# A four-layer graph network: the weight products of layer 0 put in front of its two propagations

### What does this kernel compute?

```python
def layer0(X, S):                       # X is 2048 x 512, S is 2048 x 2048
    S = S + eye(n); R = S / S.sum(axis=1, keepdims=True)
    Z = 0; Xf, Xa = X, X
    for s in range(2):
        A = adj_from_feats(Xa, W1, W2, W3)   # softmax of (Xa W1) W2 (Xa W3)^T, kept to its top 0.9 of mass
        Xf = R @ Xf
        Xa = A @ Xa
        Z = Z + (Xf @ U1s[s] + Xa @ U2s[s])
    Y = X + Z
    return layernorm(Y) * gamma + beta
# layer 1: adj @ (x @ weight) + bias
```

### What was edited?

By associativity `R (R h) U11 + (R h) U10 = R (R V + h U10)` with `V = h U11`, and `A2 Xa1 U21 = A2 W` with `W = Xa1 U21`. `stage_head` forms V and h U10 beside the first norm, and the queries and keys of step 0 there too, from tiles in SBUF; `stage_first` forms B = R V + h U10 and Xa1 = A1 h; `stage_second` forms the queries and keys, then W and Y0 = h + Xa1 U20, and then Y = Y0 + R B + A2 W; `stage_finish` reads Y and keeps the norms and the support. The ranking of the adjacency's rows moves to layer 1. The old output stage stays in the branch that is taken where a search must be done again.

```diff
+def stage_head(nc, m, x_view):
...
+            @block.scalar
+            def _(act):
...
+                for t in range(T):
+                    b = t % 2
+                    act.wait_ge(norm.done, t + 1)
+                    wait(act, turner.low, t - 1)
+                    norm.relu(act, h[:, b], x[:, t % 4], b).then_inc(made, 1)
+                    act.wait_ge(made, t + 1)
+                    wait(act, stored["nat"][b], 16 * (t // 2))
+                    turner.scalar_high(act, t, b, h[:, b])
+                    if t:
+                        highs(t - 1)
+                    wait(act, hu_ready, t - 1)
+                    wait(act, k_ready, t - 1)
+                    wait(act, stored["turned"][b], 16 * (t // 2))
+                    turner.scalar_copy(act, t, b)
+                    if t:
+                        takes(t - 1)
+                highs(T - 1)
+                takes(T - 1)
+
+            @block.tensor
+            def _(pe):
+                def values(t):
+                    b = t % 2
+                    wait(pe, v_low, t - 1)
+                    product(pe, ps_v[:, b], turner.pairs(b, m.u11)).then_inc(v_ready, 1)
+                    pe.wait_ge(q_low, t + 1)
+                    pe.matmul(ps_q[:, 0, P:2 * P], m.w2[:, 0, 0], qs[:, b], start=True, stop=False)
+                    pe.matmul(ps_q[:, 0, P:2 * P], m.w2[:, 1, 0], qs[:, b], start=False, stop=True).then_inc(p_ready, 1)
+                    wait(pe, hu_made, t - 1)
+                    product(pe, ps_u[:, b], turner.pairs(b, m.u10)).then_inc(hu_ready, 1)
+
+                for t in range(T):
+                    b = t % 2
+                    turner.tensor_turn(pe, t, b)
+                    if t:
+                        values(t - 1)
+                    pe.wait_ge(turner.read, t + 1)
+                    wait(pe, p_low, t)
+                    wait(pe, k_low, t)
+                    parts = [(turner.turned[:, b, 0, c], turner.turned[:, b, 1, c]) for c in range(DC)]
+                    product(pe, ps_q[:, 0, 0:P], [((m.w1[:, 0, c], m.w1[:, 1, c]), parts[c]) for c in range(DC)]).then_inc(q_ready, 1)
+                    product(pe, ps_q[:, 1, 0:P], [((m.w3[:, 0, c], m.w3[:, 1, c]), parts[c]) for c in range(DC)]).then_inc(k_ready, 1)
+                values(T - 1)
...
+def stage_first(nc, m):
...
+                def sum_r(t):
+                    b = t % 2
+                    dve.wait_ge(r_ready, t + 1)
+                    dve.wait_ge(hu_loaded[b], 16 * (t // 2 + 1))
+                    dve.scalar_tensor_tensor(out=out32["r"][:, :], in0=ps_r[:, b], scalar=m.inv_row[:, t:t + 1], in1=hu[:, b],
+                                             op0=ALU.mult, op1=ALU.add).then_inc(r_summed, 1)
...
+def stage_second(nc, m, a):
...
+            @block.tensor
+            def _(pe):
...
+                for t in range(4):
+                    logits_of(t)
+                    values(2 * t)
+                    values(2 * t + 1)
+                for t in range(8, T):
+                    values(t)
+                for t in range(T):
+                    begin_y(t)
+                logits_of(4)
+                logits_of(5)
+                for p in range(1, G + 1):
+                    t, q = 2 * p - 2, 2 * (p + 2)
+                    turn_e(t)
+                    rows(t, 0)
+                    leave_rest(t)
+                    rows(t, 1)
+                    turn_e(t + 1)
+                    rows(t, 2)
+                    leave_rest(t + 1)
+                    rows(t, 3)
+                    if q < T:
+                        logits_of(q)
+                    attend(t)
+                    if q < T:
+                        logits_of(q + 1)
+                    for quarter in range(4):
+                        rows(t + 1, quarter)
+                    attend(t + 1)
...
+def stage_finish(nc, m, a, x_view):
...
             @block.tensor
             def _(pe):
-                def y_product(g, b):
-                    t = 2 * g + b
-                    pe.wait_ge(loaded[b], 48 * (g + 1))
-                    wait(pe, x1_made, t - 1)
-                    pe.matmul(ps_y[:, b], m.ident_sw[:, :], h[:, b, 0], start=True, stop=False)
-                    pe.matmul(ps_y[:, b], m.ident_sw[:, :], h[:, b, 1], start=False, stop=False)
-                    pairs = [((parts[:, b, i, 0, c], parts[:, b, i, 1, c]), (u[k][:, 0, c], u[k][:, 1, c]))
-                             for i, k in enumerate(names) for c in range(DC)]
-                    product(pe, ps_y[:, b], pairs, start=False).then_inc(y_ready, 1)
...
                 def body(g, _):
-                    y_product(g, 0)
-                    if not (isinstance(g, int) and g == 0):
-                        s_product(2 * g - 1, 1)
-                    y_product(g, 1)
-                    s_product(2 * g, 0)
+                    for b in range(2):
+                        t = 2 * g + b
+                        turner.tensor_turn(pe, t, b)
+                        pe.wait_ge(turner.read, t + 1)
+                        wait(pe, s_read, t - 1)
+                        product(pe, ps_s[:, b], turner.pairs(b, w)).then_inc(s_ready, 1)
                 groups(pe, body)
...
                 def body(g, _):
                     for b in range(2):
                         t = 2 * g + b
                         first_norm.gpsimd(pool, t, b)
                         second_norm.gpsimd(pool, t, b)
                         turner.gpsimd_low(pool, t, b, h2[:, b])
-                        support_low(t, b)
+                        pool.wait_ge(s_high, t + 1)
+                        pool.tensor_tensor(sup_split[:, b, 1], sup[:, b], sup_split[:, b, 0], ALU.subtract).then_inc(s_low, 1)
                 groups(pool, body)
...
@@ stage_l1, VectorE's loop @@
                         if three:
                             seq.vector_scores(dve, three[0], three[1])
+                        dve.wait_ge(row_loaded[b], 16 * (g + 1))
+                        dve.tensor_copy(row_head[:, :], adj_row[:, b, 0:1])
+                        dve.max(near_value[:, :], adj_row[:, b])
+                        dve.drain()
+                        dve.max_index(near_index[:, :], near_value[:, :], adj_row[:, b]).then_inc(ranked, 1)
+                        dve.drain()
+                        dve.tensor_copy(m.near_value[:, at(8 * t, 8)], near_value[:, :])
+                        dve.tensor_copy(m.near_index[:, at(8 * t, 8)], near_index[:, :])
```

More of the change, by code:

```diff
@@ L911, in next, with log_bits @@
         return self.n
[L915 to L926, removed]
+L = 1.0 / (SQ * SQ)
+def log_bits(x):
+    return x.bitcast(I32)
@@ L936, in stage_select @@
[L936 to L964, removed]
@@ L988, in stage_select @@
[L988 to L996, removed]
+        self.m, self.s, self.first, self.e, self.ps_l = m, s, s == 0, e, ps_l
@@ new lines, in __init__ @@
+        if not self.first:
+            self.wanted, self.equal = sb("wanted", [P, 2, M]), sb("equal", [P, 2, 2, 8])
+            self.early, self.ties = sb("early", [P, 2, 4 * segs]), sb("ties", [P, 3, 2])
+            self.ones, self.rank = sb("ones", [P, 4 * segs]), sb("rank", [P, 8])
+        self.stats, self.moments = sb("stats", [P, 2, self.samples, 6]), sb("moments", [P, E, 2, 2])
+        self.names = ("row_max neg_max total goal lz mu v half sd rs sdn w y u t neg_t dens over sign count f before step "
+                      "shift slope ratio g lam a under inv tmp clipped").split()
@@ new lines, in density @@
+    def density(self, pool, p):
+        v = {n: self.val[n][:, p % self.E] for n in self.names}
+        pool.tensor_tensor(v["tmp"], v["y"], v["y"], ALU.mult).then_inc(self.guessing, 1)
+        pool.wait_ge(self.guessing, self.made.next())
+        pool.tensor_scalar(v["tmp"], v["tmp"], 0.5, None, ALU.mult).then_inc(self.guessing, 1)
+        pool.wait_ge(self.guessing, self.made.next())
+        pool.tensor_tensor(v["tmp"], v["tmp"], v["u"], ALU.subtract).then_inc(self.guessing, 1)
+        pool.wait_ge(self.guessing, self.made.next())
+        exp_to(pool, v["dens"], v["tmp"]).then_inc(self.guessing, 1)
+        pool.wait_ge(self.guessing, self.made.next())
+        pool.tensor_tensor(v["dens"], v["dens"], v["sdn"], ALU.mult).then_inc(self.guessing, 1)
+        pool.wait_ge(self.guessing, self.made.next())
@@ new lines, in sort_top @@
+    def sort_top(self, dve, p):
+        v = {n: self.val[n][:, p % self.E] for n in self.names}
+        pair = slice(2 * p, 2 * p + 2)
+        dve.drain()
+        dve.tensor_tensor(self.m.check[:, 0, self.s, pair], v["total"], v["under"], ALU.subtract)
+        dve.tensor_reduce(self.m.check[:, 1, self.s, pair], self.cand[:, :, :, 7], AX.X, ALU.max)
+        dve.tensor_copy(self.m.check[:, 2, self.s, pair], v["goal"])
+        if not self.first:
+            dve.tensor_copy(self.early[:, :, :], self.cand[:, :, 0:self.segs // 2].rearrange("p b g k -> p b (g k)"))
+        dve.drain()
```

(134 more changed lines are left out.)

1339 lines of the change are left out of this document (860 added, 479 removed).

### What did one profiled run look like?

How to read it: one execution, slowest core, us unless ns; L and a number is a source line. 1 busy time by engine, 2 the same in 40 slices (tenths; PEclk the granted TensorE clock), 3 DMA queues, 4 the chain that set the end, 5 groups by cost and what they waited for, 6 DMA issues and landing times. The chain is left out here.

```text
span 2035.0 us, 23189 instructions
## 1 busy us (share of the span) xinstructions
PE 1480.8 (73%) x7344; PEld 719.9 (35%) x7344; DVE 1194.1 (59%) x3171; ACT 665.8 (33%) x917; POOL 516.1 (25%) x1239
## 2 busy tenths in 40 slices
PE   1256999999995438779777988098888299993354
PEld 1123444444442114434343444044333044441122
DVE  2137887777732186676677663256666325554796
ACT  3333344433321536544645432211111212221121
POOL 2214222222200354342444300011112111111552
PEclk9977999999997668889889999599999699997677
DMA  4654444444113500100111110455445444431552
GB/s 133 209 206 156 156 161 166 150 156 140 63 42 120 205 26 27 63 31 32 62 42 52 37 37 22 156 197 186 186 186 192 154 152 161 164 137 50 174 158 95
DMA packets 89350, 246.29 MB, mean 121 GB/s; under 512 B 10240, under 2 KB 10240, under 8 KB 76928
## 3 DMA queue, kind: packets, MB, share of 16 engines
q1 hardware_dynamic: 60032, 185.45, 26.1%
q10 hardware_dynamic: 25344, 46.28, 6.0%
q0 software_dynamic: 3840, 12.98, 2.2%
HBM read 169.05 MB, written 75.63 MB: 120 GB/s over the span
## 5 line engine op out<-in xcount | busy, mean ns | idle before, releaser
L169 PE MATMUL p_out_r<-p_xf,p_panel 128*128 128x512 f16 x512 | 201.6, 394 | 0.0
L170 PE MATMUL p_out_r<-p_xf,p_panel 128*128 128x512 f16 x512 | 201.1, 393 | 0.0
L171 PE MATMUL p_out_r<-p_xf,p_panel 128*128 128x512 f16 x512 | 200.1, 391 | 0.0
L1185 ACT ACTIVATE p_e<-p_logits,p_table 128x2048 f32<-128x2048 f32 x32 | 62.8, 1963 | 204.7 <-DVE p_table L1503 204.7
L1517 DVE MAX8 p_cand<-p_below 128x8 f32<-128x64 f32 (+1 forms) x832 | 121.6, 227 | 3.7 <-issue 1.0
L1070 PE MATMUL p_logits<-ident,p_e 128*128 128x128 f32 x512 | 77.0, 315 | 61.4 <-DVE p_e L1591 61.4
L169 PE MATMUL l_o<-l_sup,l_panel 128*128 128x512 f16 x256 | 97.8, 382 | 29.7 <-DMA l_x<-x 29.7
L1057 PE MATMUL p_logits<-k_high,qw 128*128 128x512 f16 x128 | 55.5, 433 | 84.9 <-ACT p_e L1185 81.0
L169 PE MATMUL p_out_a<-p_xa,p_et 128*128 128x512 f16 x256 | 97.1, 379 | 3.6 <-ACT p_a L1233 3.6
L169 PE MATMUL p_out_a<-p_xf,p_et 128*128 128x512 f16 x256 | 97.1, 379 | 1.6 <-ACT p_a L1233 1.6
L169 PE MATMUL o_y<-o_u,o_parts 128*128 128x512 f16 x256 | 97.8, 382 | 0.0
(11 more groups left out here) (335 smaller groups left out, 3395.6 us busy)
## 6 DMA issues: line engine op xcount, KB each, us to landing
p_raw_panel<-in_adj_panels SPq DMA_DIRECT2D x16, 1024.0 KB, 8.1
p_adj_row<-in_adj SPq DMA_DIRECT2D x16, 1024.0 KB, 5.5
panels<-p_panel SPq DMA_DIRECT2D x16, 1024.0 KB, 4.9
p_panel<-panels SPq DMA_DIRECT2D x16, 1024.0 KB, 5.3
o_parts<-turned SPq DMA_DIRECT2D x16, 1024.0 KB, 5.9
o_adj_row<-in_adj SPq DMA_DIRECT2D x16, 1024.0 KB, 8.2
l_panel<-panels SPq DMA_DIRECT2D x16, 1024.0 KB, 5.6
q_xt<-turned SPq DMA_DIRECT2D x2, 4096.0 KB, 13.6
```

Of the source, the lines that this page charges most:

```text
L169: pe.matmul(out, ah, bh, start=start and i == 0, stop=False)
L170: pe.matmul(out, ah, bl, start=False, stop=False)
L171: last = pe.matmul(out, al, bh, start=False, stop=stop and i == n - 1)
L1185: act.activation(e[:, t % (2 * E)], ps_l[:, :], ACT.Exp, bias=val["neg_max"][:, par, b:b + 1], scale=L, accum_out=val["total"][:, par, b:b ...
```

### How long did it take before?

| | us | share of the span |
|---|---|---|
| TensorE matmul | 1480.8 | 73% |
| VectorE | 1194.1 | 59% |
| ScalarE | 665.8 | 33% |
| GpSimd | 516.1 | 25% |

### What was predicted before the run?

The prediction took the bound to change by stage, with only some moved work leaving a critical path. Its terms, 85 + 45 + 20 − 45 − 12 − 35, gave +58, about 2100 us, with 2035 to 2150 in 8 of 10.

### Faster or slower?

Run time went up by 0.98%.

The changed kernel takes 2060.19 us (median of 4 runs, 2057.46 to 2064.22); the kernel before, on the same chip, 2040.95 us. The ratio is 1.0098, with a 95% interval of 1.0076 to 1.012: slower by about 1%, or 19 us. The profiled execution of the changed kernel has a span of 2062.5 us, 27.5 us over the 2035.0 us of before; the table splits that difference at marks that both traces have (the first logits of step 0, the load of the turned rows for step 1, the first instruction behind step 1, the load of layer 3's weights, the copy of layer 3's gather indices).

What follows compares the result with a forecast made beforehand.

Steps and rivals of the forecast that it cites:

- The output stage: Output stage: 50 of 62 wide matmuls a tile go, but the serial loop through GpSimd, about 16.6 us a tile, stays.
- The lower clock: Output stage: TensorE, mostly idle, runs the support's twelve matmuls at the lower clock, about 1.3 us a tile more, +20 us.
- The fixed part: Output stage: four weight splits and the first load of the parts go, −45 us.
- Layer 1: L1 stage: the ranking, 5.2 us with its copies, makes VectorE the bound, +2.8 us a tile, +45 us.
- The head: Head: 24 wide matmuls, turns, queries and hand-overs give 10 to 12 us a tile, with two more weights, +85 us.
- Step 0: Stage 1: sixteen fewer tiles are turned, −12 us.
- the size of step 1: Stage 2: 32 turns and four ScalarE passes a tile go, W and Y0 partly fill the first search's wait, −35 us.
- ways to faster: Whole kernel: head overlaps well (+40), stage 2 becomes dense (−70), L1 hides half the ranking, near 2005 us; faster 0.17.
- dense in matmuls: Stage 2, in the strongest way to faster: its loop becomes dense in matmuls, −70 us.

### Why was the prediction right in direction and too high in size?

The forecast was slower, by 58 us; the kernel is slower by 19 us. The main cause of what was measured is the new place of the ranking of rows. With the ranking alone put back into the stage of the two norms, where VectorE is idle, the kernel took 2039.94 us, a ratio of 0.9995 (0.9982 to 1.0007) to the kernel before: the place of this one helper is worth the whole slow-down, and the rewritten products by themselves came out even. They came out even because much of the work was taken from TensorE where TensorE did not set the pace, and put where it lengthened what did: the head, the first stage, with V, h U10 and the queries beside the norm, became 78 us longer, while step 1 (the second propagation) gave back 56 us, step 0 (the first) 20 us and the output stage only 13 us: 78 us against 89. Layer 1, which got the ranking, became 39 us longer.

The output stage: right. It was said that 50 of 62 wide matmuls a tile would go without shortening it, because the tile is a ring that closes on GpSimd. A tile went from 16.7 to 18.1 us, with TensorE's busy time down from 44.36 to 13.64 us of 50. With GpSimd's two powers of the next tile set ahead of the support's low half in the changed kernel, and nothing else, a tile took 13.2 us and the kernel 1990.71 us, 70 us less. The Trainium skill, page "PSUM — Partial Sum Buffer", section "Engine vs sequencer instructions", says that the queues of ScalarE, VectorE and GpSimd are strictly first in, first out; these runs agree, for one reordered program was worth 70 us. The lower clock was to add 1.3 us a tile, and the tile grew by 1.4, though no run sets the clock's share in it apart. The fixed part was put at −45 us and was about −36.

Layer 1: right in its cause, a little high. The ranking was to make VectorE the bound, +2.8 us a tile and +45 us; the stage grew by 38.7 us, and was 35.6 us shorter with the ranking put back.

The head: near in size, and only half right in mechanism. +85 us were forecast from 10 to 12 us a tile, with all 24 wide matmuls in the tile's chain; it is 9.9 us in most tiles, and +78.0 us. But with nine of the twelve h U10 matmuls left out, a tile whose matmuls of V ran at the upper clock still took 9.94 us, as with all of them. V's twelve matmuls are in the ring, since the norm of the next tile stands behind V's low half in VectorE's program; h U10's are not, and VectorE's part was missing from the forecast. That run's mean tile rose from 10.5 to 11.5 us, since the granted clock fell from 0.95 to 0.82 and V ran at the lower level in more tiles.

Step 0: −12 us were forecast from the sixteen turns alone; it gave 20.0. A pair of tiles took 55.0 us in the middle of the loop and takes 50.9. No run was made on it, so its cause stays open.

The step that failed is the size of step 1, −35 us forecast and −55.6 measured, the largest error of the sum (the terms miss the traces' 27.5 us by 30 us: step 1 by 21, step 0 by 8, the head by 7, layer 1 by 6, and the output stage by 12 the other way). It was sized by the work that goes, 32 turns and some ScalarE passes, and by a front that fills a wait; no wait in the loop itself was read for it. But VectorE did 324 us of work in the loop in both kernels, and needed 471 us before and 360 us after: what went was waiting, not VectorE's work. (The products W and Y0, put ahead of the loop, made its start 39 us later and the end grew by 17 us, against 111 us gained in the loop.) The longest such wait of VectorE in the kernel before was for ScalarE's half of R's tile, 59.7 us in four pairs of tiles. Nor is that wait by itself worth its number: with the split, turn and store of R's tile left out of step 1 of the kernel before, the kernel gained 11 us and a pair took 68.7 us in place of 69.3, because the next waits in the program took its place. With the low half of A's tile moved behind the search as well a pair came to 65.0, with ScalarE's take of R's tile moved ahead in its program to 62.5, with two accumulators for R to 59.8 us. So several hand-overs held one ring, from one selection (of the rows' top 0.9) over the turn, the products and the logits to the next, and each gave less than its wait: the last removed 8.6 us of waiting and gained 2.7 us. The Trainium skill, "Perfetto Trace Analysis", section "Matmuls", wants independent groups of matmuls to rotate through different PSUM banks, so that the evacuation of one overlaps the next; that last run agrees, with those 2.7 us a pair. The 6 us a pair between 59.8 and the 53.7 of the changed kernel were not isolated: its own order of products, VectorE's direct use of both accumulators, and A's tile, which these runs still split and turned, all remain candidates. TensorE's clock, up from 0.88 to 1.00 in four pairs, is at most about 3 of the 15.6 us a pair, by the steps between its matmuls. The forecast had this outcome among its ways to faster, as a loop "dense in matmuls" at −70 us: TensorE is now busy for 350 of the loop's 360 us, and −55.6 lies nearer to that than to −35. That way, with its +40 for the head and half of the ranking, adds up to about 1998 us, not to the 2005 written there.

The spans differ by 27.5 us and the timed medians by 19.2 us, because the profiled executions lie at the ends of the runs: the changed kernel's is its slowest (2064.22 us), and that of before (2037.0 us) is below its fastest timed one (2037.61 us).

### What carries over to other kernels?

Before work is taken from an engine, follow one tile round the stage and ask which instruction lets the next tile start; if the busiest engine is not in that ring, or has a wait in it, its work is not the price. A wait in an in-order program is no term of a sum: behind it stands the next one, and what counts is the length of the ring without it. And work that has no deadline belongs where its engine stands idle in every tile, at the cost of one tile that can't hide it.

### What did the hardware show that I had not expected?

Less work on TensorE made a stage longer: with 9 of 24 wide matmuls a tile left out of the head, the granted clock went from 0.95 to 0.82, the matmuls left in the slow tiles started 0.43 us apart in place of 0.215, and the head ended 13.2 us later. In the stage of the two norms, where TensorE has only twelve wide matmuls in 18 us, the clock stayed at 0.60.
